# Batch statistics of a graph network from transposed block pairs, instead of sums by matmuls with ones

### Which function is being tuned?

```python
def _bn_train(x, g, b):
    mu = jnp.mean(x, axis=0)
    var = jnp.var(x, axis=0)
    return (x - mu) * jax.lax.rsqrt(var + EPS) * g + b
...
h = _gatv2(x, src, dst, eattr, Wl1, Wr1, We1, att1, b1, n)   # xl = x @ Wl, xr = x @ Wr, edges, + b
h = _prelu(_bn_train(h, g1, beta1), a1)
h = _gatv2(h, src, dst, eattr, Wl2, Wr2, We2, att2, b2, n)
h = _bn_train(h, g2, beta2)
return _prelu(residual + h, a2)
```

### What was edited?

DVE no longer needs sums from PE. While DVE finishes the blocks of `H`, PE transposes each finished pair of blocks (four tiles of 125 by 125) into one of four PSUM banks. In layer 0, ACT copies each transposed pair into `XL`, as `hraw`, and DVE takes two `bn_stats` per pair from there; the left stage of layer 1 then reads `hraw` and has no transposes. In layer 1 DVE takes its `bn_stats` straight from PSUM. A few operations on columns of 128 features join the 25 pairs' statistics. `H` is no longer centred; the shift carries the mean. The loops over the blocks are unrolled. Layer 0's weight products of DVE come after the scale instead of before it; in layer 1 four transposes of the columns, broadcast, give the rows for the scaling. The load of `x` into `XL` still waits for all 100 finished blocks; GpSimd no longer waits for the sums.

```diff
...
@@ -158,11 +158,18 @@
         zs = sb("zs", [P, 2, G, W])
-        mu, scale_row = zs[:, 0, 0, 0:D], zs[:, 0, 1, 0:D]
+        scale_row, shift_row = zs[:, 0, 0, 0:D], zs[:, 0, 1, 0:D]
         mk = sb("mk", [P, 2, TE])
         ETs = sb("ETs", [P, 2, TE])
         Es = sb("Es", [P, 2, G, PB])
         staged = mk
+        NP = NB // 2
+        pair_stats = mk[:, :, :].rearrange("p s e -> p (s e)")[:, 0:NP * 12].rearrange("p (q s) -> p q s", s=12)
+        part_dev = ETs[:, 0, P:P + NP * 4].rearrange("p (q s) -> p q s", s=4)
+        part_sum = sb("part_sum", [P, 4])
+        bn_mean = sb("bn_mean", [P, 2])
+        bn_var = sb("bn_var", [P, 2])
+        hraw = XL[:, :, 0:2 * PB]
         hT = H[:, :, 0:2 * PB]
...
@@ -477,11 +483,9 @@
                         sp.dma_start(xl_v[a:b_, c * CB:(c + 1) * CB], XL[a:b_, c * CB:(c + 1) * CB]).then_inc(s_table, 16)
-                if l:
-                    sp.wait_ge(s_bn_col, 1)
                 for i, v in enumerate((b_d, g_d, beta_d)):
-                    sp.dma_start(rows[:, i, :], v.partition_broadcast(P)).then_inc(s_rows, 16)
-                sp.dma_start(slope[:, :], a_d.partition_broadcast(P)).then_inc(s_rows, 16)
+                    sp.dma_start(cols[:, l, i, :], v.rearrange("(c k) -> k c", c=2), allow_slow_non_contiguous=True).then_inc(s_cols, 16)
+                sp.dma_start(slope[:, l:l + 1], a_d.partition_broadcast(P)).then_inc(s_cols, 16)
                 sp.wait_ge(s_edges_out, 16 * 6)
...
@@ -628,7 +632,6 @@
             pool.wait_ge(s_x2, 32)
-            pool.wait_ge(s_sum, 4)
             for c in range(CH):
...
@@ -689,11 +692,11 @@
                         s = p % 2
-                        act.wait_ge(s_bn_tp, p + 1)
+                        act.wait_ge(s_bn_raw, p + 1)
                         if p >= 2:
                             act.wait_ge(s_bn_x, p - 1)
                         for c in range(2):
-                            copied = ps[:, 4 + s, 2 * c * PB:2 * (c + 1) * PB].rearrange("p (b n) -> p b n", b=2)
+                            copied = hraw[:, 2 * p:2 * p + 2, c * PB:(c + 1) * PB]
                             a.activation(hT[:, 2 * p:2 * p + 2, c * PB:(c + 1) * PB], copied, ACT.Relu, bias=bn_col[:, 2 + c:3 + c], scale=bn_col[:, c:c + 1])
...
@@ -765,18 +768,21 @@
                 act.wait_ge(s_self_w, l + 1)
-                for k, j in periods(act, NB, SL, 0):
-                    if reused(k, 0, SL) or l:
-                        act.wait_ge(s_self_h, l * NB + k - SL + 1)
-                        act.sem_inc(s_tick)
-                    a.activation(xj[0:PB, j, 1, 0:D].unsqueeze(1), H[0:PB, bass.ds(k, 1), :], ACT.Copy,
-                                 scale=RS[0:PB, bass.ds(k, 1)]).then_inc(s_self_t, 1)
-
-                for c in range(CH):
-                    act.wait_ge(s_sq_in, l * CH + c + 1)
-                    a.activation(chunk(XRn, c), chunk(Hn, c), ACT.Square).then_inc(s_sq, 1)
+                def raw_out(p):
+                    act.wait_ge(s_bn_tp, p + 1)
+                    a.activation(hraw[:, 2 * p:2 * p + 2, :].rearrange("p b (c n) -> p c b n", c=2),
+                                 ps[:, 4 + p % 4, 0:4 * PB].rearrange("p (c b n) -> p c b n", c=2, b=2), ACT.Copy).then_inc(s_bn_raw, 1)
+
+                for p in range(NP + 2):
+                    if p < NP:
+                        for k in (2 * p, 2 * p + 1):
+                            if k >= SL or l:
+                                act.wait_ge(s_self_h, l * NB + k - SL + 1)
+                            a.activation(xj[0:PB, k % SL, 1, 0:D], H[0:PB, k, :], ACT.Copy, scale=RS[0:PB, k:k + 1]).then_inc(s_self_t, 1)
+                    if l == 0 and p >= 2:
+                        raw_out(p - 2)
                 act.wait_ge(s_var, CH + 1 + l)
-                a.activation(scale_row, scale_row, ACT.Sqrt, bias=eps_col[:, :], scale=1.0).then_inc(s_root, 1)
+                a.activation(bn_var[:, :], bn_var[:, :], ACT.Sqrt, bias=eps_col[:, :], scale=1.0 / N).then_inc(s_root, 1)
             def tokens_copied(k0):
...
@@ -838,18 +844,8 @@
             t.matmul(ps[0:PB, 4, 0:STEPS], ones[0:NB - 1, 0:PB], after[0:NB - 1, :], start=True, stop=True).then_inc(s_blocks, 1)
-            def node_sum(srcv, b_, **flags):
-
-                return t.matmul(ps[:, 0, 0:D], ones[0:PB, :], srcv[0:PB, bass.ds(b_, 1), 0:D], **flags)
-
             for l in range(2):
                 base = l * STEPS
-                if l:
-                    pe.wait_ge(s_bn, 1)
-                    for i, row in enumerate((scale_row, rows[:, 2, :])):
-                        for c in range(2):
-                            mm = t.transpose(ps[:, 6, (2 * i + c) * P:(2 * i + c + 1) * P], row[:, c * P:(c + 1) * P], ident[:, :])
-                    mm.then_inc(s_bn_T, 1)
                 pe.wait_ge(s_wext, l + 1)
...
@@ -871,19 +867,12 @@
                 else:
-                    for p in range(NB // 2 + 1):
-                        if p < NB // 2:
-                            if p >= 2:
-                                pe.wait_ge(s_bn_h, p - 1)
-                            for c in range(2):
-                                for b_ in range(2):
-                                    mm = t.transpose(ps[:, 4 + p % 2, (2 * c + b_) * PB:(2 * c + b_ + 1) * PB], H[0:PB, 2 * p + b_, c * P:(c + 1) * P], ident[0:PB, 0:PB])
-                            mm.then_inc(s_bn_tp, 1)
-                        if p:
-                            pe.wait_ge(s_bn_x, p)
-                            for k in (2 * p - 2, 2 * p - 1):
+                    for p in range(NP):
+                        pe.wait_ge(s_bn_x, p + 1)
+                        for k in (2 * p, 2 * p + 1):
+                            if k >= 2:
                                 pe.wait_ge(s_xl, NB + k - 1)
-                                left_product(k)
+                            left_product(k)
                 if l == 0:
...
@@ -969,21 +958,21 @@
                 pe.wait_ge(s_self_z, NB * (l + 1))
-                for k, j in periods(pe, NB - SL, SL, SL):
-                    pe.wait_ge(s_self_h, l * NB + k + 1)
-                    ins = node_sum(H, k, start=isinstance(k, int) and k == 0, stop=isinstance(k, int) and k == NB - 1)
-                ins.then_inc(s_sum, 1)
-                for c in range(CH):
-                    pe.wait_ge(s_sq, l * CH + c + 1)
-                    node_sum(XR, c * CB, start=c == 0, stop=False)
-                    with pe.Fori(0, CB // 2 - 1) as turn:
-                        for u in range(2):
-                            node_sum(XR, turn * 2 + (c * CB + 1 + u), start=False, stop=False)
-                    ins = node_sum(XR, (c + 1) * CB - 1, start=False, stop=c == CH - 1)
-                ins.then_inc(s_sum, 1)
-
+                for p in range(NP):
+                    pe.wait_ge(s_self_h, l * NB + 2 * p + 2)
+                    if p >= 4:
+                        pe.wait_ge(s_bn_st if l else s_bn_raw, l * NP + p - 3)
+                    for c in range(2):
+                        for b_ in range(2):
+                            mm = t.transpose(ps[:, 4 + p % 4, (2 * c + b_) * PB:(2 * c + b_ + 1) * PB], H[0:PB, 2 * p + b_, c * P:(c + 1) * P], ident[0:PB, 0:PB])
+                    mm.then_inc(s_bn_tp, 1)
+
+            pe.wait_ge(s_bn_col, 2)
+            for i in range(4):
+                mm = t.transpose(ps[:, 6, i * P:(i + 1) * P], bn_col[:, i:i + 1].to_broadcast([P, P]), ident[:, :])
+            mm.then_inc(s_bn_T, 1)
             pe.wait_ge(s_moe_w, 48)
-            t.transpose(ps[:, 6, 0:NX * FC], b1_rows, ident[0:NX * FC, 0:NX * FC]).then_inc(s_b1T, 1)
+            t.transpose(ps[:, 3, 0:NX * FC], b1_rows, ident[0:NX * FC, 0:NX * FC]).then_inc(s_b1T, 1)
             pe.wait_ge(s_b1T, 2)
...
@@ -1381,34 +1370,53 @@
                 v.engine_nop().then_inc(s_self_w, 1)
-                for k, j in periods(dve, NB, SL, 0):
-                    dve.wait_ge(s_self_t, l * NB + k + 1)
-                    dve.sem_inc(s_tick)
-                    v.scalar_tensor_tensor(H[0:PB, bass.ds(k, 1), :].rearrange("p o d -> p (o d)"), XL[0:PB, bass.ds(k, 1), 0:D].rearrange("p o d -> p (o d)"),
-                                           PS_[0:PB, bass.ds(k, 1)], xj[0:PB, j, 1, 0:D], ALU.mult, ALU.add).then_inc(s_self_h, 1)
-                dve.wait_ge(s_self_h, NB * (l + 1))
-
-                dve.wait_ge(s_sum, 2 * l + 1)
-                dve.wait_ge(s_rows, 64 * (l + 1))
-                link(v.scalar_tensor_tensor(mu, ps[:, 0, 0:D], 1.0 / N, rows[:, 0, :], ALU.mult, ALU.add))
-                link(v.tensor_tensor(mu, rows[:, 0, :], mu, ALU.subtract))
-                for c in range(CH):
-                    v.tensor_tensor(chunk(Hn, c), chunk(Hn, c), over(mu, CB), ALU.add).then_inc(s_sq_in, 1)
+                def pair_sums(p):
+                    dve.wait_ge(s_bn_tp if l else s_bn_raw, l * NP + p + 1)
+                    for c in range(2):
```

(72 more changed lines are left out.)

### Where does the old version spend its time?

One profiled execution on the slowest core, in us unless ns is written; L12 is line 12 of the kernel. 1 busy time (PEld: TensorE's weight loads), 2 busy tenths in 40 slices (PEclk: granted clock), 3 DMA queues, 4 the chain that ended last, 5 costly groups with the idle time before them and its releaser, 6 DMA issues.

```text
span 3715.1 us, 88800 instructions
## 1 busy us (share of the span) xinstructions
PE 3259.7 (88%) x16826; PEld 2613.5 (70%) x16827; DVE 2684.5 (72%) x9078; ACT 2678.5 (72%) x8154; POOL 1922.0 (52%) x1908
## 2 busy tenths in 40 slices
PE   3999999999999998789999999999998624599993
PEld 2788888888888887577777777777776524366662
DVE  4488888888888887757888888888888797112113
ACT  1399999999999997546999999999997423121210
POOL 1266666666666663006777777777774025211110
PEclk9999999999999999899999999999999855799997
DMA  6355555555555553034666666666663543121215
GB/s 138 92 132 137 137 137 138 136 137 138 137 136 138 137 138 77 11 92 105 152 152 151 153 150 152 152 152 151 152 153 92 99 127 92 55 86 66 74 54 149
DMA packets 306989, 451.06 MB, mean 121 GB/s; under 512 B 53204, under 2 KB 244869, under 8 KB 306922
## 3 DMA queue, kind: packets, MB, share of 16 engines
q0 software_dynamic: 94336, 247.57, 26.5%
q1 hardware_dynamic: 212586, 202.75, 22.1%
HBM read 399.95 MB, written 49.87 MB: 121 GB/s over the span
## 4 chain that ended last, share of the span: by engine, by line
PE 18%; issue 13%; DVE 12%; ACT 4%; DVEq 3%; SPq 1%; DMA 1%; POOL 1%; ACTq 1%; POOLq 0%
PE ps L1044 6%; PE ps L1034 6%; DVE zs L1328 4%; PE ps L948 4%; PE ps L914 2%; ACT ST L751 1%; DVE nlog L1311 1%; DVE zs L1311 1%; DVEq L1269 1%; ACT resc L744 1%; DVE mk L1302 1%; POOL tok_buf L641 1%; DVE new_min L1302 1%; DVE HD L1495 1%; ACT mpos L728 1%
## 5 line engine op out<-in xcount | busy, mean ns | idle before, releaser
L627 POOL DMA_INDIRECT xj<-xl_table,src_step x1760 | 1728.9, 982 | 1002.8 <-issue 470.4
L948 PE MATMUL ps<-XR,ST 128*128 x3520 | 956.7, 394 | 57.1 <-ACT ST L751 40.6
L914 PE MATMUL ps<-xj,Es 128*125 128x258 f32 x3520 | 917.8, 383 | 5.6 <-ACT Es L721 2.1
L1311 DVE CUSTOM_DVE_ANT_0 zs<-zs,att_relu 128x256 f32<-128x256 f32 x1760 | 784.4, 483 | 6.2 <-ACT zs L715 2.6
L948 PEld LDWEIGHTS ps<-XR,ST 128*128 128x128 f32 x3520 | 600.4, 190 | 205.5 <-issue 158.0
L914 PEld LDWEIGHTS ps<-xj,Es 128*125 128x125 f32 x3520 | 621.2, 188 | 104.9 <-DVE HD L1286 23.8
L1328 DVE TENSOR_TENSOR zs<-xj,ps 128x514 f32<-128x514 f32 x880 | 603.0, 685 | 30.9 <-PE ps L948 25.1
L1286 DVE SCALAR_TENSOR_TENSOR HD<-HD,resc,ps 125x258 f32 x880 | 423.6, 481 | 254.8 <-PE ps L914 137.9
L715 ACT ACTIVATE zs<-zs 128x512 f32<-128x512 f32 x880 | 545.6, 620 | 26.0 <-issue 14.2
L728 ACT ACTIVATE mpos<-dst_b,node_off 125x256 f32<-125x256 f32 x880 | 438.6, 498 | 94.2 <-DVEq L1260 48.1
L1302 DVE CUSTOM_DVE_ANT_0 mk<-mpos,ps,old_min 125x256 f32<-125x256 f32 x880 | 420.2, 477 | 54.6 <-issue 27.6
(11 more groups left out here) (253 smaller groups left out, 3973.6 us busy)
## 6 DMA issues: line engine op xcount, KB each, us to landing
dst_b<-dst_rows SPq DMA_DIRECT2D x880, 128.0 KB
xj<-xl_table,src_step POOLq DMA_INDIRECT x1760
XR<-in_L_ffn_w SPq DMA_DIRECT2D x16, 1024.0 KB, 7.8
ST<-ea_rows SPq DMA_DIRECT2D x880, 2.0 KB
xl_table<-XL SPq DMA_DIRECT2D x10, 1128.8 KB
tok_buf<-mpos SPq DMA_DIRECT2D x1, 7869.0 KB
XR<-tok_buf SPq DMA_DIRECT2D x8, 903.0 KB
y_tok<-mpos SPq DMA_DIRECT2D x1, 6144.0 KB
```

Of the source, the lines that this page charges most:

```text
L627: g.indirect_dma_start(xj[:, s, u, :], None, xl_table[l], bass.IndirectOffsetOnAxis(src_step[:, u, k:k + 1], 0)).then_inc(s_xj[s], 16)
L914: mm = t.matmul(ps[0:PB, 6, 0:WT], Es[:, s, u, :], xj[:, r, u, :], start=u == 0, stop=u == G - 1)
L948: mm = t.matmul(ps[:, 2 * s + u, 0:W], ST[:, r, u * P:(u + 1) * P], XR[:, bass.ds(blocks[j], 1), :].rearrange("p o w -> p (o w)"), start=T ...
L1311: return v.tensor_tensor_reduce(zs[:, s, u, 0:D], zs[:, s, u, 0:D], att_relu[:, :], 1.0, zs[:, s, u, D:W], ALU.mult, ALU.add, nlog[:, r, u ...
```

### How long did it take before?

| | value |
|---|---|
| median time | 3719.52 us (3716.91 to 3719.8, 3 runs) |
| profiled execution | 3716.9 us, its span 3715.1 us |
| mean granted clock of TensorE | 0.952 of full speed |
| busy share of the span | PE 88%, DVE 72%, ACT 72%, POOL 52% |
| shares of the chain that ended last | PE 18%, issue 13%, DVE 12%, ACT 4% |
| layer 0, from the end of the edge steps to the first edge step of layer 1 | about 1504 to 1700 us of the span |
| layer 1, the same up to the first scaled block | about 2899 to 2966 us |

### Faster or slower?

Faster: a run takes 0.64% less time than it did.

| | before | after |
|---|---|---|
| median time | 3718.51 us (4 runs) | 3695.21 us (4 runs, 3694.04 to 3696.27) |
| ratio | | 0.9936, 95% interval 0.9924 to 0.9949 |
| span of the profiled execution | 3715.1 us | 3692.7 us |
| mean granted clock of TensorE | 0.952 | 0.941 |

What follows compares the result with a forecast made beforehand. The prediction counted two stretches between the edge walks, each by its own last wait. Layer 0's statistics and left stage save about 37 us, layer 1 loses 11: 3719.5 - 37 + 11 = 3693 us, range 3680 to 3709.

Steps and rivals of the forecast that it cites:

- The statistics of layer 0: Layer 0, finished blocks to ACT's first scaled tile: serial sums, centring and squares go, ACT starts near 1561 us, 15 us saved.
- The 2 us allowed for waits: Layer 0's loop of blocks and statistics: 38 us of DVE work, estimated as 40 us with waits.
- The left stage: Left stage after layer 0's statistics: without PE's transposes ACT's hundred activations bound it, 50 us of 73 remain, 23 saved.
- 1 or 2 for the weight products: Layer 0's weight products, now behind the scale, give back 1 or 2 us of the saving.
- Layer 1: Layer 1's end: last block 17 us later, load of x and residual move along, DVE waits until 2987 us, 11 us lost.
- the residual decide: Layer 1: DVE's scale is ready some 8 us sooner, but GpSimd's residual behind the load of x sets the end.
- The way to the other side: Left stage: PE at half clock makes it lose 27 us instead of gaining 23; about 3743 us; slower given 0.04.

### Why was the prediction right, and where only its sum was?

**Main cause.** The kernel is 23.3 us faster because layer 0 lost serial work in two places, 41.5 us together, of which layer 1 and the walk over its edges took about 19 back. The first place lies between the finished blocks and ACT's first scaled tile of layer 1. There 3.9 us of waiting for the sums and 35.2 us of centring, squares and second sum are gone; the statistics between the blocks cost 16.0 us and the chain on columns 3.7, so that 19.4 remain. The second is the left stage of layer 1, which lost 22.1 us, because the new statistics had already transposed its blocks. Layer 1's part of the change costs about 11 us: with the change in layer 0 alone the kernel took 3684.3 us, with all of it 3695.2.

**The statistics of layer 0** were forecast to save 15 us at ACT's start; they saved 19.4. The mechanism was right and the lengths a little too large: 40 us were forecast for the loop of blocks and statistics and 5 for the columns; 36.9 and 3.7 were measured. The 2 us allowed for waits were hardly needed, since DVE waited 0.8 us for the copied pairs. With every statistic of layer 0 taken twice, ACT's start came 15.0 us later, nearly all of the added 50 times 0.32 us.

**The left stage** was forecast to shrink from 73 to 50 us, bound by ACT's hundred activations, less 1 or 2 for the weight products that now stand behind the scale. From ACT's first scaled tile to the end of its last it took 72.2 us before and 50.0 us after; together with the right products behind it the stretch lost 22.1. The reading of ACT's idle time as a wait for PE's transposes holds: with the transposes alone put back, ACT waited 30.5 us for them again, the stretch took 119.3 us (118.9 before, 96.8 in the changed kernel), and the kernel was at 3720.6 us, where it had started.

**Layer 1** was forecast to lose 11 us, with the load of `x` behind the last block as the reason; from the first block on it lost 13.8 (11.3 + 0.8 + 1.7). The forecast came this close by luck, out of two terms that were both off. The last finished block was to come 17 us later and came 11.3 us later, because the unrolled blocks start 0.39 us apart instead of 0.46 and the last pairs' statistics come behind the last block. Of the 17 us, 6 were to be hidden, since DVE was said to meet the first residual at about 2976 us in the kernel before. That kernel's DVE starts on it at 2979.4, and nothing was hidden: counted from the first finished block, DVE reached the residual 12.3 us later than before. The reason is right: with the statistics taken behind all 50 blocks, the load started 14.0 us sooner and the kernel took 3680.1 us, though its statistics ended at the same time. One step in it was wrong. The prediction had the residual decide, as if DVE, with its scale ready sooner, scaled the first ten blocks while `x` loads. In fact DVE waited 29.2 us ahead of the scaling, for the experts' bias, whose small load sits behind `x` in SP's queue. With that load issued ahead of `x` the kernel took 3689.1 us, and the time from the last block to the end fell from 788.6 to 783.0 us. The diff did not touch this load and the old trace hid it: there the scale itself came only at 2964.3 us, and the wait for the bias was 1.0 us.

**What was not in the forecast** is 4.8 us in the walk over layer 1's edges (1150.8 to 1155.6 us), which the change leaves alone. Fifty empty DVE instructions ahead of it brought it back to 1150.5 us and the kernel to 3689.4; why their number matters is open. Layer 0's gain was 4.5 us larger than forecast, layer 1's loss 3 us larger, and the stretch with the walk took 5.8 more: that the total came within 3 us of the forecast is partly luck, since these cancel.

**The way to the other side**, in which PE runs at half its clock all through the left stage and the kernel takes about 3743 us, did not come about. Half the clock was there, but ahead of the stage: it fell to 1.2 GHz between 1510 and 1512 us, when PE had been without work since 1506.8, and stayed there through the loop of statistics, where PE's 7.7 us of work in 10 hid behind a full DVE. In the left stage PE was busy without a break from 1559.7 us on, and the clock was half up to 1562 us only, 0.88 from 1562 to 1564 us and full (2.4 GHz) from there on.

### What carries over to other kernels?

When an engine idles in a stage for what another one makes there, look for where that product was already at hand; here keeping it was worth as much as the new statistics. Work slipped into a loop is priced by what waits for the loop's last item as well: the same statistics gained time in layer 0, where only the chain behind them waited, and lost it in layer 1, where a 35 us load waited for the last block. And when a critical wait moves earlier, list everything in the same queue behind it, since a small load that cost 1 us before may be the next to bind.

### What did the hardware show beside this?

- The number of instructions ahead of a loop counts. The same walk took 1150.4 to 1150.8 us or 1155.6 to 1157.2 us, and fifty more DVE instructions ahead of it changed the longer into the shorter. In the longer kind a turn of eight steps takes 21.06 us, in the shorter 20.95; the difference is a stand of DVE of 1.08 to 1.10 us at one place of the turn, which is 0.95 to 0.98 us in the shorter. The Trainium skill, "Runtime: NRT & Kernel Launch", section "Instruction fetch mechanics", says that instructions are fetched in blocks of 256, and that a taken branch whose target is not in the two blocks at hand makes the engine wait until its block is fetched. Whether that happens here no run shows.
- Short DVE operations can take as long as GpSimd's long ones beside them. With the change in layer 0 alone, four of them of 0.17 to 0.43 us took 4.35 to 4.57 us each while GpSimd's five subtractions ran at 4.46 us apiece, and in the changed kernel the first scaling took 6.0 us instead of 2.8. The Trainium skill, "SBUF — State Buffer", section "Who interferes with whom", has DVE and GpSimd share one pair of ports. It says that DVE operations with two SBUF inputs contend with GpSimd's reads there, and that in a 2-port mode, which copies and `tensor_scalar` can enter, whoever comes first holds the pair for the whole instruction. The trace agrees: the four were one operation with two SBUF inputs, one copy and two `tensor_scalar`, while the memsets and the copy from PSUM right behind them took 0.07 to 0.22 us with GpSimd still at work.
- ACT's scaled tiles of 128 by 250 started 0.49 us apart when read from SBUF and 0.44 to 0.45 us apart when read from PSUM (584 and 559 ns each). Over a hundred of them that makes an estimated 4 us that the kept transposes gave back, since ACT bounds the stage.
